# Rank steps spread over the first groups of a segment sum

**Trace summary.** The page is one execution under the profiler, slowest core; times in us unless marked ns, Lnnn a source line. Parts: engine busy times, 40 slices in busy tenths (PEclk is TensorE's granted clock), DMA queues, the critical chain, the costliest instruction groups (busy, mean ns, idle before and its releaser), DMA issues.

```text
span 1694.1 us, 49821 instructions
## 1 busy us (share of the span) xinstructions
PE 1491.6 (88%) x16835; PEld 1361.5 (80%) x16835; DVE 1307.0 (77%) x3571; ACT 799.1 (47%) x2250; POOL 1041.1 (61%) x1014
## 2 busy tenths in 40 slices
PE   7368889879899889889979979989887999979997
PEld 3157778778789889789979979979886888869996
DVE  8499577697787688688779768768665888858887
ACT  7536568667457457547646656645452000000005
POOL 1223557767777777767777777777777777750000
PEclk9569999999999999999999999999998999989998
DMA  9673456667778788878878878878887999968882
GB/s 320 230 234 105 145 163 207 200 194 252 241 239 281 242 259 273 258 226 271 274 243 270 275 243 262 275 247 258 258 255 221 311 315 313 320 199 229 229 232 84
DMA packets 348014, 408.92 MB, mean 241 GB/s; under 512 B 30099, under 2 KB 237074, under 8 KB 347634
## 3 DMA queue, kind: packets, MB, share of 16 engines
q1 hardware_dynamic: 278966, 259.49, 52.4%
q0 software_dynamic: 48144, 133.61, 21.6%
q10 hardware_dynamic: 20652, 12.64, 2.6%
HBM read 252.47 MB, written 153.16 MB: 239 GB/s over the span
## 4 chain that ended last, share of the span: by engine, by line
PE 46%; POOL 21%; issue 10%; ACT 8%; DVE 8%; DMA 5%; DVEq 1%; SPq 0%; POOLq 0%; ACTq 0%
POOL bounce L548 17%; PE p_sort L1266 8%; PE p_sort L1268 8%; PE p_sort L1245 8%; PE p_sort L1264 7%; PE p_raw L1245 5%; DMA bounce<-rows,row_at 4%; PE p_y L1245 4%; POOL bounce L558 4%; ACT arena L631 2%; ACT pool_w L604 2%; PE p_last L1264 2%; PE p_rank L1209 2%; ACT rows L666 2%; DVE place L1011 1%
## 5 line engine op out<-in xcount | busy, mean ns | idle before, releaser
L548 POOL DMA_INDIRECT bounce<-raw,raw_at x642 | 676.3, 1053 | 195.7 <-issue 195.1
L1268 PE MATMUL p_sort<-byte,place 128*128 128x128 bf16 x3888 | 699.4, 222 | 0.0
L1266 PE MATMUL p_sort<-byte,place 128*128 128x128 bf16 x3888 | 699.3, 221 | 0.0
L1264 PE MATMUL p_sort<-data,place 128*128 128x129 bf16 x2907 | 530.2, 226 | 35.2 <-DVE byte L1004 32.1
L1019 DVE TENSOR_TENSOR onehot<-node_iota,blk 128x596 f32<-128x596 f32 x526 | 408.7, 777 | 145.6 <-PE p_y L1245 65.0
L558 POOL DMA_INDIRECT bounce<-rows,row_at x324 | 340.9, 1052 | 200.6 <-ACT rows L666 127.6
L1266 PEld LDWEIGHTS p_sort<-byte,place 128*128 128x128 bf16 x3888 | 387.3, 100 | 7.6 <-issue 0.3
L1268 PEld LDWEIGHTS p_sort<-byte,place 128*128 128x128 bf16 x3888 | 381.4, 98 | 0.0
L1245 PE MATMUL p_sort<-onehot,blk 128*128 128x149 f32 x2304 | 338.9, 300 | 30.1 <-DVE onehot L1019 26.4
L1245 PEld LDWEIGHTS p_sort<-onehot,blk 128*128 128x128 f32 x2304 | 310.0, 192 | 59.0 <-issue 34.5
L664 ACT CAST rows<-p_last 128x129 bf16<-128x129 f32 x324 | 99.6, 307 | 483.7 <-PE p_sort L1268 356.2
(11 more groups left out here) (216 smaller groups left out, 1315.8 us busy)
## 6 DMA issues: line engine op xcount, KB each, us to landing
blk<-bounce SPq DMA_DIRECT2D x526, 258.0 KB
data<-in_edge_attr_dram SPq DMA_DIRECT2D x161, 384.0 KB
raw<-in_edge_attr_dram SPq DMA_DIRECT2D x83, 384.0 KB
bounce<-zeros SPq DMA_DIRECT2D x5, 2064.0 KB, 18.7
bounce<-raw,raw_at POOLq DMA_INDIRECT x642
raw<-in_edge_attr_dram ACTq DMA_DIRECT2D x24, 384.0 KB
bounce<-zeros SPq DMA_DIRECT2D x22, 258.0 KB, 5.8
bounce<-zeros POOLq DMA_DIRECT2D x21, 258.0 KB, 6.2
```

The lines of the kernel that those rows point to most:

```text
L548: pool.indirect_dma_start(out=bounce_e[:, :], out_offset=bass.IndirectOffsetOnAxis(ap=raw_at[:, n:n + 1], axis=0), in_=raw[:, n // T % RGR ...
L1264: nc.tensor.matmul(upper(g, k), lhsT=lhsT, rhs=tile[:, t, :].bitcast(bf16)[:, 1::2], start=(t == 0), stop=(t == T - 1))
L1266: nc.tensor.matmul(lower(g, k), lhsT=lhsT, rhs=byte1[:, g % SORTS, t, :], start=(t == 0), stop=False)
L1268: last = nc.tensor.matmul(lower(g, k), lhsT=lhsT, rhs=byte0[:, g % SORTS, t, :], start=False, stop=(t == T - 1))
```

**Timings so far.**

| what | value |
|---|---|
| median of 3 runs | 1695.25 us (1688.35 to 1697.63) |
| profiled execution, its own time | 1695.73 us |
| its span in the profile | 1694.1 us |
| busy TensorE matmul / VectorE / ScalarE / GpSimd | 1491.6 / 1307.0 / 799.1 / 1041.1 us |
| first and last start of a group's sort matmuls | 86.5 and 1287.6 us |
| stores from GpSimd: rows, raw tiles | 324 of 1052 ns, 642 of 1053 ns |

**Computes.**

```python
agg = segment_sum(edge_attr, src, num_segments=6250)
out = (concat([x, agg], axis=1) @ W1 + b1) @ W2 + b2
result = layernorm(x + out)
```

**Change tried.** Eight things differ.

- The counts of the second part of the raw tiles (150 columns) are made by VectorE with an accumulating comparison, no longer by a ScalarE pass.
- Only the first rank part of batch 0 comes ahead of the sorts; the others follow at groups 2 and 6 on TensorE (3 and 7 on ScalarE, 7 to 12 on VectorE).
- The 36 steps and marks of batch 0 lie in groups 0 to 4, nine a group, and `place_rows(0)` at group 6. `step` has 12 buffers instead of 4.
- Batch 1's steps come four a group from group 7, its buckets four a group from group 10.
- In every later batch the parts of the rank are four groups apart instead of three.
- The list of blocks is made from group 44 on instead of group 2, one segment a group; `acc` is cleared at group 62 instead of 14.
- The first raw piece is 132 tiles instead of 156, ranked two buckets a group instead of three; raw stores start at group 24 instead of 16, the second piece's ranking at 24 instead of 20.
- The node transposes start at group 10 instead of 6.

```diff
-    PIECES = ((0, 0, 156), (0, 156, 492), (1, 492, TILES))
+    PIECES = ((0, 0, 132), (0, 132, 492), (1, 492, TILES))
+    BEGIN_B = Y * T + PARTS[1][0]
-    RAW_FROM = 16
-    PIECE_FROM = (0, 20, 140)
+    RAW_FROM = 24
+    PIECE_FROM = (0, 24, 140)
-    X_AT = 6
-    LIST_AT = 2
-    CLEAR_AT = 14
+    X_AT = 10
+    LIST_AT = 44
+    CLEAR_AT = 62
+    STEPS = 12
+    def steps_with(s, i):
+        per, at = (2, 0) if s else (4, 7)
+        return [(s + 1) * BATCH + j for j in range(per * (i - at), per * (i - at) + per) if i >= at and j < groups_of(s + 1)]
+    def first_steps(g):
+        return range(9 * g, 9 * g + 9) if 0 <= g < 4 else ()
...
 # ScalarE, counting
-                for k, (c0, c1) in enumerate(PARTS):
-                    here = ring[:, b % BSLOTS, Y * T + c0:Y * T + c1]
-                    last = nc.scalar.activation(here, here, ACT.Copy, accum_out=raw_cnt[:, k, b:b + 1])
-                last.then_inc(raw_counted, 1)
+                here = ring[:, b % BSLOTS, Y * T:BEGIN_B]
+                nc.scalar.activation(here, here, ACT.Copy, accum_out=raw_cnt[:, 0, b:b + 1]).then_inc(raw_counted, 1)
...
 # ScalarE, ahead of the groups and in them
-            for g in range(4):
-                make_step(g)
...
-            for c in range(len(parts_of(0))):
-                take_ranks(0, c, count)
-                count += 1
-                for g in range(4 + c * 12, min(16 + c * 12, BATCH)):
-                    make_step(g)
+            take_ranks(0, 0, 0)
...
+                for j in first_steps(g):
+                    make_step(j)
+                if g in (3, 7):
+                    take_ranks(0, count, count)
+                    count += 1
...
 # VectorE, counting
-                nc.vector.tensor_scalar(ring[:, b % BSLOTS, :], q16[:, :], float(b), None, ALU.is_equal
+                nc.vector.tensor_scalar(ring[:, b % BSLOTS, 0:BEGIN_B], q16[:, 0:BEGIN_B], float(b), None, ALU.is_equal
                                         ).then_inc(hot_ready, 1)
+                nc.vector.tensor_scalar(ring[:, b % BSLOTS, BEGIN_B:COLS], q16[:, BEGIN_B:COLS], float(b), None,
+                                        ALU.is_equal, ALU.add, accum_out=raw_cnt[:, 1, b:b + 1]).then_inc(part_b_counted, 1)
...
 # VectorE, in the groups
-                if g == 0:
+                if g == 6:
                     place_rows(0)
...
-                if g == LIST_AT + 1:
-                    for j in range(SEGS):
-                        compare_segment(j)
+                if 0 <= g - LIST_AT - 1 < SEGS:
+                    compare_segment(g - LIST_AT - 1)
...
-                for j in range(3 * g, 3 * g + 3):
+                for j in range(2 * g, 2 * g + 2):
                     if j < NB + 2:
                         rank_raw(0, j)
...
 # TensorE, ahead of the groups and in them
             rank(0, 0, 0)
-            for g in range(12):
-                mark(g)
-            for c in range(1, len(parts_of(0))):
-                rank(0, c, count)
-                count += 1
-                for g in range(c * 12, c * 12 + 12):
-                    mark(g)
...
+                for j in first_steps(g - 1):
+                    mark(j)
+                if g in (2, 6):
+                    rank(0, count, count)
+                    count += 1
```

More of the change, by code:

```diff
@@ L95, in bass_segment_sum_resnorm_kernel @@
     BIG = 12582912.0
-    X_AT = 6
-    LIST_AT = 2
-    CLEAR_AT = 14
+    X_AT = 10
[7 more added lines that the diff above has]
+        return range(9 * g, 9 * g + 9) if 0 <= g < 4 else ()
     def groups_of(s):
-        return min(BATCH, Y - s * BATCH)
+        return max(0, min(BATCH, Y - s * BATCH))
     def parts_of(s):
@@ L227, in bass_segment_sum_resnorm_kernel @@
         marks = sb("marks", [NB + 1, Y, 2], bf16)
-        step = sb("step", [NB + 1, 4, P], bf16)
+        step = sb("step", [NB + 1, STEPS, P], bf16)
         block_at = sb("block_at", [1, BLOCKS], i32)
@@ L328, in bass_segment_sum_resnorm_kernel @@
         raw_counted = sem("raw_counted")
+        part_b_counted = sem("part_b_counted")
         raw_cnt_ready = sem("raw_cnt_ready")
@@ L609, in make_step @@
             def make_step(g):
-                if g >= 4:
-                    act.wait_ge(marked, g - 3)
-                nc.scalar.activation(step[0:NB, g % 4, :], row_iota[:, :], ACT.Sign, bias=c_neg[:, g:g + 1]
+                if g >= STEPS:
+                    act.wait_ge(marked, g - STEPS + 1)
+                nc.scalar.activation(step[0:NB, g % STEPS, :], row_iota[:, :], ACT.Sign, bias=c_neg[:, g:g + 1]
                                      ).then_inc(step_ready, 1)
@@ L641, in _ @@
             act.wait_ge(step_filled, 1)
-            for g in range(4):
-                make_step(g)
             act.wait_ge(rows_cleared, 1)
             take_byte1(0)
+            take_ranks(0, 0, 0)
             take_byte1(1)
-            count = 0
-            for c in range(len(parts_of(0))):
-                take_ranks(0, c, count)
-                count += 1
-                for g in range(4 + c * 12, min(16 + c * 12, BATCH)):
-                    make_step(g)
+            count = 1
             for g in range(Y):
@@ L671, in _ @@
                         write_raw_keys(j)
-                if s + 1 < BATCHES:
[L673 to L677, removed]
+                for j in first_steps(g):
[3 more added lines that the diff above has]
+                    count += 1
+                if s + 1 < BATCHES:
+                    for j in steps_with(s, i):
+                        make_step(j)
+                    if i in (22, 26, 30) and (i - 22) // 4 < len(parts_of(s + 1)):
+                        take_ranks(s + 1, (i - 22) // 4, count)
                         count += 1
@@ L750, in _ @@
                     dve.wait_ge(raw_counted, b - BSLOTS + 1)
-                nc.vector.tensor_scalar(ring[:, b % BSLOTS, :], q16[:, :], float(b), None, ALU.is_equal
+                    dve.wait_ge(part_b_counted, b - BSLOTS + 1)
+                nc.vector.tensor_scalar(ring[:, b % BSLOTS, 0:BEGIN_B], q16[:, 0:BEGIN_B], float(b), None, ALU.is_equal
                                         ).then_inc(hot_ready, 1)
+                nc.vector.tensor_scalar(ring[:, b % BSLOTS, BEGIN_B:COLS], q16[:, BEGIN_B:COLS], float(b), None,
+                                        ALU.is_equal, ALU.add, accum_out=raw_cnt[:, 1, b:b + 1]).then_inc(part_b_counted, 1)
                 if b == BSLOTS - 1:
@@ L775, in _ @@
             dve.wait_ge(raw_counted, NB)
+            dve.wait_ge(part_b_counted, NB)
             nc.vector.tensor_copy(raw_cnt16[:, :, :], raw_cnt[:, :, :]).then_inc(raw_cnt_ready, 1)
@@ L919, in make_bucket @@
                     dve.wait_ge(ranks_done, sum(len(parts_of(r)) for r in range(s)))
+                    dve.wait_ge(product_ready, sum(len(parts_of(r)) for r in range(s)))
                 return nc.vector.tensor_scalar(buckets[:, b, 0:n], q16[:, s * BC:s * BC + n], float(b), None,
@@ L1044, in _ @@
                     compare_list()
-                if g == LIST_AT + 1:
-                    for j in range(SEGS):
-                        compare_segment(j)
[L1048 to L1054, removed]
+                if 0 <= g - LIST_AT - 1 < SEGS:
+                    compare_segment(g - LIST_AT - 1)
+                if 0 <= g - LIST_AT - SEGS - 1 < 2 * len(LISTS):
+                    take_list(g - LIST_AT - SEGS - 1)
+                if g in (7, 10):
+                    multiply(0, count, count)
+                elif g in (8, 11):
+                    halve(0, count, count)
+                    add_up(0, count, count)
+                elif g in (9, 12):
+                    finish_slots(0, count, count)
                     count += 1
                 if s + 1 < BATCHES:
-                    b0, many = (3 * (i - 3), 3) if s == 0 else (2 * i, 2)
+                    b0, many = (4 * (i - 10), 4) if s == 0 else (2 * i, 2)
                     if 0 <= b0 < NB:
-                        for b in range(b0, b0 + many):
+                        for b in range(b0, min(b0 + many, NB)):
                             last = make_bucket(s + 1, b)
@@ L1064, in _ @@
                         place_rows(s + 1)
-                    c, kind = divmod(i - 25, 3)
+                    c, kind = divmod(i - 25, 4)
                     if 0 <= c < len(parts_of(s + 1)):
@@ L1071, in _ @@
                             add_up(s + 1, c, count)
-                        else:
+                        elif kind == 2:
                             finish_slots(s + 1, c, count)
                             count += 1
-                for j in range(3 * g, 3 * g + 3):
+                for j in range(2 * g, 2 * g + 2):
                     if j < NB + 2:
@@ L1193, in mark @@
                     pe.wait_ge(ranks_ready, sum(len(parts_of(r)) for r in range(s)))
-                nc.tensor.matmul(p_mark(s)[:, g % BATCH * 2:(g % BATCH + 1) * 2], lhsT=step[:, g % 4, :],
```

(14 more changed lines are left out.)

**Forecast.** It took engines waiting on one another at the start and GpSimd's stores at the end as the limits. Its sum, -24 + 13.6 + 1 = about -9.5 us, gave 1686 us, range 1670 to 1700 us.

**After the run.** The edit saved 2.6% of the run time.

The changed kernel took 1649.52 us (median of 4 runs, 1647.18 to 1656.03); the kernel before took 1696.44 us beside it. The ratio is 0.9735, 95% interval 0.9688 to 0.9781: 47 us less, where 9.5 us less was forecast (1686 us). The profiled execution took 1649.21 us, its span 1647.6 us.

A forecast was written before the change was run, and what follows sets the result against it.

The forecast's parts named there:

- early gain: At the start: lighter counting, an earlier first sort and faster groups bring group 22 some 24 us earlier.
- ten raw stores left behind the last row: At the end, on GpSimd: stores starting eight groups later leave ten more behind the last group, 10 x 1.36 = 13.6 us.
- the clear: At group 62, where GpSimd already stores raw edges: clearing the sums costs a microsecond or two, 1 in the sum.
- The counting: At the start: the short ScalarE pass goes to VectorE, worth perhaps 3 us; ScalarE's pace was read as 35 us.
- The first sort's copy: At the start: the first sort needs only the first rank, so it starts some 9 us sooner.
- two raw buckets a group instead of three: In the early groups: with the list moved away, this brings a group from about 5 us nearer 3.4 us.
- The stall at groups 4 to 6: Near group 6: row positions come late with all four row buffers full; could eat most early gain, leaving 5 us.
- The list at group 44: At group 44: the list work should hide behind TensorE.

**Why the prediction was wrong.**

**The main cause of the 47 us.** In every batch but the last, ScalarE copied the next batch's rank part out of its one PSUM buffer three groups after TensorE had made it, and TensorE's next part and VectorE's product stood behind that copy: 51.5 and 116.6 us of waits in the kernel before. The change copies each part one group behind instead of three. Moving only the copies (groups 22, 25, 28 instead of 24, 27, 30) in the kernel before took it from 1693.52 to 1653.23 us; undoing the new rank schedule in the changed kernel brought it back to 1685.89 us. The changed kernel itself took 1649.52 us. So 36 to 40 of the 47 us are this. This fits a rule of the Trainium skill, page "Perfetto Trace Analysis", section "Matmuls": independent matmul groups should rotate through PSUM banks, so that emptying one overlaps the next. The rank parts share one buffer, and the trace agrees in that TensorE stood for it 16 times; a second buffer was not tried, emptying the one sooner was enough.

**The step that failed: the sum left this term out.** The forecast was 1686 us, 9.5 us less than before: an early gain of 24 us, less 13.6 us for ten raw stores left behind the last row, less 1 us for the clear. The rank parts of the later batches stood at nothing, and no reason was given. The list of changes names them only as "four groups apart instead of three"; the diff also moves the first copy of each batch from group 24 to 22, while VectorE's product stays at 25, and that was worth 40 us. Everything except that schedule measured 7.6 us faster than before, against a forecast of 9.5. That the rest came out so near is partly luck, as the terms below show.

**How 40 us of copies reach the end.** By two ways, both read from the traces of the kernel before and of that kernel with the copies moved early. The last raw store started at 1509.8 us and at 1470.0 us. Of these 39.8 us, 22 are there at group 86 (407.9 and 385.9 us): 13 were won by group 36 and 12 in groups 60 to 70, where batch 2's rank is made (39.8 us for those ten groups before, 27.7 with early copies), and three are lost again. The other 17.8 us were won behind group 86, where GpSimd's some 800 stores set the end: it waited for rows 26.8 us before and 10.7 us with early copies, and 29.7 us when the late copies were put back into the changed kernel. In this stretch GpSimd's stores are records of about 0.96 us or more with 0.3 us between them, some 800 in a row, about 1.36 us from one to the next once the rows are there. The Trainium skill, page "Perfetto Trace Analysis", section "What "DMA-bound" means", names an issuing engine whose track is solid with DMA slices as a limit of its own; the trace agrees.

**What stays open in it.** TensorE's granted clock rose as well, from a mean of 0.947 to 0.961 with early copies. Between 200 and 240 us it was 0.87 (in part at 1.2 GHz) in the kernel before, where TensorE had stood for the copies at 199.8 and 214.3 us, and 1.00 (2.4 GHz throughout) with early copies. How much of the 40 us is the clock, and how much TensorE's or VectorE's wait, no run separates.

**The raw stores put off: mechanism right, size not tested by itself.** Forecast were 13.6 us for ten stores. The prediction counted 154 stores behind the last row at 1.36 us; the trace has 156 at 1.34 us, which changes little. In the changed kernel ten more lie there (166) at 1.33 us each. Against the kernel before with early copies alone, the changed kernel is 20.3 us ahead at group 86 and 6.2 us ahead at the last raw store, so 14 us go there. A further delay by eight groups, from 24 to 32, cost 9.6 us by the medians and 7.6 us by the last raw store.

**The early gain: larger than forecast, for partly other reasons, and not all of it arrives.** Group 22 was forecast 24 us earlier and came 30.5 us earlier. Of this the list moved away is 9.6 us. The counting, forecast at 3 us, ended 5.4 us sooner (ScalarE's 42 buckets took 38 us before, not 35 as the prediction read it). The first sort's copy did start 14.9 us sooner, but the 9.2 us of this that come from the spread rank steps were worth nothing: with batch 0's ranks and marks put back ahead of the sorts the kernel took 1645.59 us, no slower. Groups 4 to 22 took 3.2 us each instead of 4.0, and what two raw buckets a group instead of three have in that was not tested. The sum carried the whole gain to the end. Of the lead only some 20 us reach group 86 (changed kernel 365.6, early copies alone 385.9), where some 14 us go to the raw stores; that leaves 6 us, measured 7.6 without the new rank schedule and, by the medians, 3.7 between early copies alone and the changed kernel.

**The stall at groups 4 to 6: there, with another cause that came last by a little.** It was put down to row positions made late while all four row buffers are full. The positions were written at 93.99 us; GpSimd's clears landed at 95.04 us, and the first row store started at 95.90 us behind them. ScalarE's copy of group 4 waited until 103.44 us, TensorE 8.6 us. With the positions made in group 0 again the first row store still stood 6.64 us for the clears and started at 93.01 us.

**Clear and list.** The clear at group 62 was forecast at a microsecond or two. It is one GpSimd instruction of 5.46 us (294.85 us), and VectorE stands beside it: three `place` comparisons that take about 1.0 us in the groups around took 6.80 us there, and TensorE then waited 4.40 us for VectorE. In the kernel before the same clear ran at group 14, and three comparisons of VectorE took 6.06 us beside it. What moving it cost at the end was not tested. The list at group 44 does hide behind TensorE: from 225 to 262 us of the changed kernel, where VectorE makes it, TensorE waits for nothing. Putting it back to group 2 cost 6 us by the traces.

**What to carry to other kernels.**

When engines run fixed schedules, look at the distance in loop steps between producer, copy and consumer: here a single buffer that was emptied two steps late stopped the producer and an engine that ran ahead, although every piece of work was short. Price each line of a diff that moves such a distance, also where only one number changes. A lead at the start counts only for what reaches the engine that sets the end; here about 20 of 30 us reached it, and some 14 of those were spent on stores that had been put off.

**What the runs showed that was not expected.**

- A comparison over 128x150 that also sums took VectorE 294 ns and 75 ns more for the read of its sum, beside 529 ns for the plain one over 128x1464: ten times the columns for less than twice the time.
- GpSimd's 21 clears with an address read from a register came 1.2 to 1.8 us apart (57 to 86 us) in the changed kernel, and the last landed 8.6 us after its issue; this set the time of its first row store.
- While GpSimd cleared the sums in one instruction of 5.46 us, VectorE's comparisons beside it took 6.80 us instead of about 1.0 us.
- With the late copies gone the time from group 86 to the last raw store is 1.35 to 1.36 us a store in all six kernels without them (800 to 819 stores), and 1.38 us in the two with them.
